# Routed mixture of experts on one core: the conditioning weights gathered by indirect DMA instead of built on chip

## The diff under test

A table laid out beforehand has, for each of the 4 places of an entry in a tile and each subject and channel, a row of 129 numbers: the 32 weights at that place's columns, zeros elsewhere, and the bias. GpSimd fetches with it, by four indirect DMAs of 128 rows for each group, the finished block-diagonal matrices and biases, two or three groups ahead, into a ring of three buffers. The selection on VectorE and TensorE and the spreading go away. An expert's number and the position within it come out of the slot code by 2 VectorE instructions in place of 5. Rounding and splitting of the shared weights move to the end of the first body, and the third and fourth bodies of VectorE and ScalarE are written out in place of a loop. The split of the first two experts' weights moves behind the indices, the rounding of group 3's rows to the end of the fourth body on ScalarE, and its left-over part behind the bodies on GpSimd. The rewritten tail issues the same work for the last two groups.

```diff
+HALF_CAP = CAP / 2 - 0.5
+TO_CAP = 1.5 * 2 ** 23 * CAP
...
-        subj32 = sb("subj32", [P, B + 2 * SPG, 2], BF16)
-        table_sb = sb("table_sb", [P, 2, CW], F32)
-        tab3 = sb("tab3", [P, 2, 3, CW], BF16)
-        tab_left = sb("tab_left", [P, 2, 2, CW], F32)
-        rowdiff = sb("rowdiff", [P, 2, C], BF16)
-        bias = sb("bias", [P, 2, GT], F32)
-        wblk = sb("wblk", [P, 2, GT, P], F32)
-        blocks = sb("blocks", [P, SPT, C], F32)
+        subj_sb = sb("subj_sb", [P, NT], I32)
+        subj_row = sb("subj_row", [P, NT], F32)
+        block_row = sb("block_row", [P, 1], F32)
+        row_base = sb("row_base", [P, 1], F32)
+        sel_row = sb("sel_row", [P, NT], I32)
+        wblk = sb("wblk", [P, WRING, GT, WROW], F32)
...
-            sp.dma_start(subj_sb[:, :], subj.to_broadcast([P, B])).then_inc(s["subj_in"], 16)
-            sp.dma_start(table_sb[:, :, :], table.rearrange("(h p) w -> p h w", p=P)).then_inc(s["table_in"], 16)
+            for j in range(SPT):
+                sp.dma_start(subj_sb[j * C:(j + 1) * C, :], subj[j:j + 1, :].to_broadcast([C, NT])).then_inc(s["subj_in"], 16)
...
+            def gather_weights(g):
+
+                if g == 0:
+                    pool.wait_ge(s["sel_row_done"], 1)
+                wait(pool, s["yrow_done"], (g - WRING + 1) * GT)
+                for q in range(GT):
+                    pool.indirect_dma_start(wblk[:, g % WRING, q, :], None, table,
+                                            bass.IndirectOffsetOnAxis(sel_row[:, g * GT + q:g * GT + q + 1], 0),
+                                            bounds_check=SPT * NSUB * C - 1, oob_is_err=False).then_inc(wblk_in[g % WRING], 16)
+
+            gather_weights(0)
+            gather_weights(1)
             nc.gpsimd.affine_select(out=mark[:, :], in_=mark[:, :], compare_op=ALU.is_equal, fill=0.0,
                                     base=0, pattern=[[-1, P]], channel_multiplier=1)
             nc.gpsimd.affine_select(out=earlier[:, :], in_=earlier[:, :], compare_op=ALU.is_gt, fill=0.0,
                                     base=0, pattern=[[1, P]], channel_multiplier=-1)
-            nc.gpsimd.iota(iota_p[:, :], [[1, 1]], base=0, channel_multiplier=1, allow_small_or_imprecise_dtypes=True)
             nc.gpsimd.iota(dump_p[:, :], [[1, 1]], base=HALF_N, channel_multiplier=1, allow_small_or_imprecise_dtypes=True)
             nc.gpsimd.iota(ids_i[:, :], [[P, NT]], base=-HALF_N, channel_multiplier=1)
-            nc.gpsimd.iota(slot0[:, :], [[CAP, E]], base=UNCHOSEN + 1, channel_multiplier=0,
+            gather_weights(2)
...
             for b in range(NB):
-                shared = b > 0
-                if shared:
+                shared, ahead = 0 < b <= EARLY, b * 2 + WRING
+                if b > 0:
                     carry_of(b * 2 - 1)
+                if shared:
                     left_of_h(b - 1, 0)
                     left_of_h(b - 1, 1)
+                if ahead - 1 < NG and b > 0:
+                    gather_weights(ahead - 1)
+                if b > 0:
                     scores_of(b - 1)
+                if shared:
                     left_of_h(b - 1, 2)
-                left_of_y(b, slot_of(b))
+                if b < EARLY:
+                    left_of_y(b, slot_of(b))
+                if ahead < NG:
+                    gather_weights(ahead)
                 if shared:
                     left_of_h(b - 1, 3)
                     left_of_h(b - 1, 4)
                     left_of_h(b - 1, 5)
                 carry_of(b * 2)
+            left_of_y(EARLY, slot_of(EARLY))
             carry_of(NG - 1)
             scores_of(NB - 1)
...
-                act.wait_ge(s["bias_done"], g + 1)
                 wait(act, y_stored[par], rounds * 16)
                 for q in range(GT):
                     act.wait_ge(s["y_done"], g * 2 + q // 2 + 1)
                     nc.scalar.activation(yrow[:, par, q, :], y_ps[q // 2][:, q % 2, :], ACT.Identity,
-                                         bias=bias[:, par, q:q + 1]).then_inc(s["yrow_done"], 1)
+                                         bias=wblk[:, g % WRING, q, P:WROW]).then_inc(s["yrow_done"], 1)
...
+                if b == 0:
+                    round_shared_weights()
                 if shared:
                     round_h(b - 1, 4)
                     silu(b - 1, 5)
-                if shared:
                     round_h(b - 1, 5)
+                if b > 0:
                     pay(b * 2 - 2, 0)
+                if b == EARLY:
+                    round_y(EARLY, slot_of(EARLY))
...
+                last = nc.vector.memset(block_row[j * C:(j + 1) * C, :], float(j * (NSUB * C - C)))
+            last.then_inc(s["block_row_done"], 1)
+            dve.wait_ge(s["block_row_done"], 1)
+            dve.wait_ge(s["iota_done"], 1)
+            nc.vector.tensor_tensor(row_base[:, :], block_row[:, :], iota_p[:, :], ALU.add).then_inc(s["row_base_done"], 1)
+            dve.wait_ge(s["subj_in"], SPT * 16)
+            nc.vector.tensor_scalar(subj_row[:, :], subj_sb[:, :], float(C), None, ALU.mult).then_inc(s["subj_row_done"], 1)
+            dve.wait_ge(s["subj_row_done"], 1)
+            dve.wait_ge(s["row_base_done"], 1)
+            nc.vector.tensor_tensor(sel_row[:, :], subj_row[:, :], row_base[:, 0:1].to_broadcast([P, NT]),
+                                    ALU.add).then_inc(s["sel_row_done"], 1)
...
-                nc.vector.tensor_scalar(slot_i[:, :, :], s8[:, :, :], -1.0, None, ALU.add).then_inc(s["sloti_done"], 1)
-                dve.wait_ge(s["sloti_done"], r + 1)
-                nc.vector.tensor_scalar(pos_i[:, :, :], slot_i[:, :, :], CAP - 1, None, ALU.bitwise_and)
-                nc.vector.tensor_scalar(exp_i[:, :, :], slot_i[:, :, :], 7, None, ALU.arith_shift_right).then_inc(s["split_done"], 1)
-                dve.wait_ge(s["split_done"], r + 1)
-                nc.vector.tensor_copy(pos_h[:, :, :], pos_i[:, :, :])
-                nc.vector.tensor_copy(exp_h[:, :, :], exp_i[:, :, :]).then_inc(s["code_done"], 1)
+                nc.vector.tensor_scalar(exp_h[:, :, :], s8[:, :, :], TO_CAP, -TO_CAP, ALU.add, ALU.add).then_inc(s["exp_code_done"], 1)
+                dve.wait_ge(s["exp_code_done"], r + 1)
+                nc.vector.scalar_tensor_tensor(pos_h[:, :, :], s8[:, :, :], HALF_CAP, exp_h[:, :, :],
+                                               ALU.add, ALU.subtract).then_inc(s["code_done"], 1)
...
-                build_blocks(first, 0)
-                build_blocks(second, 1)
-                if not shared:
-                    split_shared_weights()
-                if shared:
+                if b > 0:
...
                 choose(first, 0)
-                select(b + 1)
                 shifted_logits(second, 1, b)
+                if b == 0:
+                    split_shared_weights()
                 if shared:
                     add_shared(b - 1)
...
-            for e in range(2):
-                for k in range(KD):
-                    left_of_w(e, e, k)
             indices()
             for e in range(XS):
                 read_index(e, e, 0)
             write_index(0, 0)
+            for e in range(2):
+                for k in range(KD):
+                    left_of_w(e, e, k)
 
             def left_of_x(e, slot):
...
-            def select_weights(g, par):
-
-                pe.wait_ge(s["sel_done"], g + 1)
-                wait(pe, s["ytr_done"], (g - par) * 2)
-                for q in range(GT):
-                    for h in range(2):
-                        for part in range(3):
-                            last = mm(selw_ps[par][:, q, :], sel[:, par, h, q * P:(q + 1) * P], tab3[:, h, part, :],
-                                      start=(h + part == 0), stop=(h + part == 3))
-                last.then_inc(s["selw_done"], 1)
-
             def rows(g, par, rounds):
 
-                pe.wait_ge(s["wblk_done"], g + 1)
+                pe.wait_ge(wblk_in[g % WRING], (g // WRING + 1) * GT * 16)
                 pe.wait_ge(x_in[par], (rounds + 1) * 16)
                 for h in range(2):
                     wait(pe, s["yrow_done"], g * GT + 2 * h - 2)
                     if par == 0:
                         wait(pe, s["zadd_done"], rounds * 2 + h - 3)
                     for q in range(2 * h, 2 * h + 2):
-                        last = mm(y_ps[h][:, q % 2, :], wblk[:, par, q, :],
+                        last = mm(y_ps[h][:, q % 2, :], wblk[:, g % WRING, q, 0:P],
                                   x_all[:, bass.ds(g * GT + q, 1), :].rearrange("p a n -> p (a n)"), start=True, stop=True)
                     last.then_inc(s["y_done"], 1)
...
-                select_weights(first, 0)
-                select_weights(second, 1)
+                rows(first, 0, b)
                 fill(0)
-                rows(first, 0, b)
                 fill(1)
-                if shared:
+                if b > 0:
+                    if b == 1:
+                        pe.wait_ge(s["one_hot_const"], 1)
```

(157 more changed lines are left out.)

61 lines of the change are left out of this document (21 added, 40 removed).

## What the kernel has to compute

```python
y = einsum('bct,bcd->bdt', x, weights[subjects]) + bias[subjects][:, :, None]
xf = y.reshape(4096, 256)
scores = softmax(xf @ gate_w.T)                    # 64 experts
gate_vals, idx = top_k(scores, 6)
pos = running count of rows per expert; keep = pos < 128
xe = xpad[buf]                                     # rows of each expert, 64 x 128 x 256
ye = (silu(xe @ w1.T) * (xe @ w3.T)) @ w2.T        # inner size 176
routed = sum over the six of ye[expert, pos] * keep * gate_val
z = (silu(xf @ sw1.T) * (xf @ sw3.T)) @ sw2.T      # inner size 352
out = x + routed + z
```

## Baseline

| | |
|---|---|
| time, median of 3 runs | 410.01 us (408.29 to 414.08) |
| the profiled execution | 408.79 us, span 407.0 us |
| busy over the span | PE 334.0 us (82%), VectorE 299.5 us (74%), ScalarE 200.8 us, GpSimd 220.0 us |
| first expert's gather starts | 138.49 us |
| mean DMA throughput | 211 GB/s |

### Its profile

The page is one execution under the profiler, slowest core; times in us unless marked ns, Lnnn a source line. Parts: engine busy times, 40 slices in busy tenths (PEclk is TensorE's granted clock), DMA queues, the critical chain, the costliest instruction groups (busy, mean ns, idle before and its releaser), DMA issues. The chain is left out here.

```text
span 407.0 us, 9164 instructions
## 1 busy us (share of the span) xinstructions
PE 334.0 (82%) x2451; PEld 299.7 (74%) x2451; DVE 299.5 (74%) x907; ACT 200.8 (49%) x472; POOL 220.0 (54%) x203
## 2 busy tenths in 40 slices
PE   2879999999925387899998999899999998799810
PEld 1669899899824276787787888788887876689810
DVE  5395999999998366676767786776777686654864
ACT  1735557456542254565554575645565555442300
POOL 5225325335320377887788887888777777460000
PEclk9969999999965579999999999999999999999975
DMA  7856616705308459999998999999999989559997
GB/s 215 274 178 191 204 49 208 234 2 180 105 0 250 145 143 277 242 259 246 228 240 208 266 260 254 237 220 235 260 234 240 242 221 257 124 56 302 315 380 252
DMA packets 62973, 85.77 MB, mean 211 GB/s; under 512 B 9217, under 2 KB 46945, under 8 KB 62945
## 3 DMA queue, kind: packets, MB, share of 16 engines
q1 hardware_dynamic: 50656, 66.53, 52.2%
q0 software_dynamic: 12288, 18.88, 24.1%
HBM read 58.92 MB, written 26.48 MB: 210 GB/s over the span
## 5 line engine op out<-in xcount | busy, mean ns | idle before, releaser
L465 POOL DMA_INDIRECT acc_dram<-front,wi x64 | 104.4, 1632 | 32.8 <-issue 9.5
L456 POOL DMA_INDIRECT back<-rows_dram,ri x64 | 70.4, 1099 | 35.8 <-DVE ri L889 16.6
L883 DVE TENSOR_TENSOR ylo<-w,yhi 128x352 fp32r<-128x352 f32 x128 | 66.5, 521 | 6.9 <-ACT yhi L600 6.3
L1218 PE MATMUL bank<-w,front 88*128 88x256 f32 x256 | 65.8, 379 | 0.6 <-DVE front L945 0.6
L1109 PE MATMUL bank<-yhi,sw13hi 128*128 128x256 f32 (+1 forms) x192 | 56.7, 295 | 1.0 <-DVE hf L799 1.0
L1109 PE MATMUL bank<-yhi,sw13lo 128*128 128x256 f32 (+1 forms) x192 | 54.6, 284 | 0.0
L1109 PE MATMUL bank<-ylo,sw13hi 128*128 128x256 f32 (+1 forms) x192 | 54.3, 283 | 0.0
L1200 PE MATMUL bank<-yhi 128*128 128x352 f32 x128 | 50.9, 397 | 2.2 <-DVE ylo L883 2.1
L600 ACT CAST yhi<-w 128x704 fp32r<-128x704 f32 x64 | 50.6, 792 | 0.0
L1218 PEld LDWEIGHTS bank<-w,front 88*128 88x128 f32 x256 | 45.5, 189 | 4.3 <-issue 0.8
L623 ACT COPY front<-bank 128x256 f32<-128x256 f32 x64 | 23.8, 372 | 42.6 <-PE bank L1218 29.3
(11 more groups left out here) (125 smaller groups left out, 776.3 us busy)
## 6 DMA issues: line engine op xcount, KB each, us to landing
w<-w_t SPq DMA_DIRECT2D x64, 352.0 KB, 4.4
w<-w_t SPq DMA_DIRECT2D x64, 176.0 KB
acc_dram<-zeros SPq DMA_DIRECT2D x13, 512.0 KB, 6.2
x_all<-x SPq DMA_DIRECT2D x8, 512.0 KB, 5.7
rows_dram<-front SPq DMA_DIRECT2D x8, 512.0 KB, 3.2
out<-x_all SPq DMA_DIRECT2D x8, 512.0 KB, 5.8
back<-acc_dram SPq DMA_DIRECT2D x6, 512.0 KB, 7.4
y_all<-acc_dram SPq DMA_DIRECT2D x6, 512.0 KB, 7.9
```

What stands on the lines that cost most here:

```text
L456: pool.indirect_dma_start(xe[:, slot, :], None, rows_dram, bass.IndirectOffsetOnAxis(ri[:, slot, 0:1], 0), bounds_check=N - 1, oob_is_err= ...
L465: pool.indirect_dma_start(acc_dram[a], bass.IndirectOffsetOnAxis(wi[:, slot, 0:1], 0), ey[:, slot, :], None, bounds_check=N + CAP - 1, oob ...
L883: nc.vector.tensor_tensor(w13lo[slot % 2][:, k, :], w13[:, slot, k, :], w13hi[slot % 2].bitcast(F32)[:, k, :], ALU.subtract).then_inc(s["w ...
L1218: last = mm(ey_ps, ehT[0:IH, slot % 2, k, :], w2[:, slot, k, :], start=(k == 0), stop=(k == 1))
```

## On the chip

Change in run time: +2.5%.

The changed kernel took 420.13 us, median of 4 runs (416.75 to 422.16), against 410.43 us: a ratio of 1.0253, 95% interval 1.0211 to 1.0296. It is slower by 9.7 us. The forecast was 403.4 us. In this document medians are of all executions, while ratios and their intervals leave out those that fell in the chip's slower state, so the two can differ a little.

The account below looks back on a forecast made before the run. TensorE was taken to bound the steady bodies and VectorE's chain the stretch behind the last body. 410.0 us before, minus 8.1 us removed (3.4 + 4.7), plus 1.5 us at the start, gave 403.4 us, range 397 to 410.

Parts of the forecast that it names:

- charged 1.5 us net: Start of the routing stage: later first product and later shared-weight split, partly made up, cost 1.5 us net.
- a selection wait that goes: Start: the first selection wait vanishes, which with the third group's earlier product makes up part of the delay; no separate size.
- GpSimd was busy only 2.25 us of 10, so I charge nothing: Steady bodies: the 20 gathers cost GpSimd about 5 us per group but delay nothing, so 0 us charged.
- strongest way to the other side: Gathers queue behind input loads and delay GpSimd's residuals: 6 us at start, 3 us in each of three bodies; 417 us; 0.06.
- The removed work: Routing stage: selection, spreading and slot-code work taken away saves 8.1 us in all, 3.4 plus 4.7 us.
- 3.4 us forecast: Second and third steady bodies: TensorE, the tighter engine, loses 48 small matmuls a pair, saving 2 x 1.7 = 3.4 us.
- 4.7 us forecast: Behind the last body, on VectorE's chain: last selection 2.1, two groups' slot codes 1.6, lag about 1 us saved.
- 0.8 us a group: VectorE's slot codes: estimated 0.8 us saved per group, their first step alone being 537 ns.
- TensorE's share, 1.7 us a body: Steady bodies: each shortens only by the 1.7 us of small matmuls that TensorE loses.

## Afterwards

### Why the prediction was wrong

The main cause of the slowdown: 32 indirect gathers were put on GpSimd, at 1.06 us each and 0.3 us between them, at two places where that delays other engines: ahead of the first product, and inside the bodies (the code for two groups each), where they pushed GpSimd's arithmetic onto VectorE's. With the first three groups' matrices loaded by plain DMAs instead, the kernel took 409.0 us, 11.1 us less than the changed one; with the 20 gathers inside the bodies left out it took 411.9 us, 8.2 us less; without any gather and with both moved splits put back, 403.7 us. The single gains overlap and can't be added, and as ratios to the kernel before, measured beside each, they are 9.6, 8.7 and 14.8 us.

**The start was charged 1.5 us net; it cost 5.85 us.** The prediction put the first product at 13 to 16 us, and it came at 15.37 us, 5.6 us later than before. The failed step is what was set against it. I let the third group's product, which comes before the shared expert now, and a selection wait that goes make up for most of the delay. Nothing of it was made up: the third group's logits came 5.85 us later. The split of the shared weights behind the second group's logits was not hidden either. VectorE reaches it only when the second group's logits are done, and the first shared-expert matmul waited 5.18 us for it. With the split alone put back where it was, the kernel took 415.3 us, 4.9 us less, but the third group's logits still came 3.75 us later than before. So the late first product is the larger part, and the late split seems to hurt only behind it: with plain loads for the first three groups and the split kept late, the third group's logits came at 34.3 us (39.9 us before the change); with no gather at all and the split early, at 40.4 us, where TensorE waited 3.9 us behind the rounding of the shared weights, and ran at its lower clock from 17 to 30 us (mean granted clock 0.51).

**"GpSimd was busy only 2.25 us of 10, so I charge nothing" was the largest error.** That was the quietest stretch of the stage, 80 to 90 us; the stretches on either side had 4.33 and 5.13 us. And a share of busy time says nothing on what waits behind a queue in strict order. Four gathers hold the queue for 5.2 us. What stood behind them was pushed onto two steps of VectorE. The scores slid onto the floor on the logits (the instruction that raises the small ones to a lower bound), which took 1.75 and 1.52 us in two bodies (1.20 and 0.58 us before, 0.29 us undisturbed). Three subtractions slid onto the one-hot of the positions (a comparison that marks each row's place), which took 4.94 and 4.96 us (1.95 and 4.13 us before). TensorE waited 3.8 and 1.7 us for the product that VectorE makes next. By the traces, the gathers inside the bodies cost 6.9 us over these two bodies: 62.26 us with them, 55.39 us without. Moving two of GpSimd's subtractions behind the gathers, with every gather kept, took 4.9 us off the two bodies in the trace, to 57.39 us. The kernel's time, 414.6 us, is 5.5 us lower by the medians but 2.5 us by the ratios to the kernel before, whose intervals overlap. So much of the cost inside the bodies was contention between GpSimd's arithmetic and VectorE, and not the gathers' length. The gathers brought most of it about, but part was there before the change.

The Trainium skill, "SBUF — State Buffer", section "Who interferes with whom", says that VectorE and GpSimd share a pair of ports under an exclusive lock, and that a VectorE instruction with two SBUF inputs contends with a GpSimd one that reads SBUF. The traces agree: the one-hot, with two SBUF inputs, takes 4.94 us beside GpSimd's subtractions and 1.97 us with GpSimd idle. The same section says that tensor_scalar can enter a mode that takes the shared pair, and that of two such instructions the one that issues first holds it while the other blocks fully. Full blocking fits the floor on the logits, a tensor_scalar, which started at 46.65 us and ended at 48.40 us, 0.2 us behind the GpSimd multiplication that ran until 48.22 us. The order does not show in these rows: a gather was being issued when the floor started, but the multiplication started only at 47.16 us, behind the floor. With the shared weights' split put back early, the floor took 3.31 us and ended at 47.86 us, 0.15 us behind GpSimd's last subtraction.

**The forecast's strongest way to the other side came true in size, and only in part by its mechanism.** It gave 6 us at the start and 3 us in each of three bodies, 417 us. Measured were 5.85 us up to the third group's logits and 6.9 us of gathers' cost over two bodies. Behind the seventh group's logits nothing was lost: up to the indices 35.4 us with the gathers and without. It had TensorE and VectorE wait for GpSimd's residuals, but TensorE waited for those only 1.3 us between 20 and 90 us; what cost was the slowing of VectorE. That its total lies near 420 us is partly luck, since the start of the experts, which it left out, lost another 1.9 us. I gave it 0.06 and should have costed it from what runs beside VectorE on GpSimd.

**The removed work: 5.6 us in place of 8.1 us.** The 5.6 us is what the kernel without any gather and with both splits put back gained (4.4 us by the ratio). The parts bear out the mechanism: there the two steady bodies took 2.2 us less than before (3.4 us forecast) and the rest of the routing stage 3.4 us less (4.7 us forecast), while its start came 0.5 us later, with the split early as before the change. One mis-sized term is the slot codes, from which an expert's number and place are read. I took 0.8 us a group from a mean of 537 ns, which contention had stretched: at the end of the stage, where GpSimd is idle, the five old instructions took 0.81 us from first start to the next one-hot and the two new ones 0.44 us. That is 0.37 us a group, or 0.9 of the 1.3 us missing behind the bodies. The 1.2 us missing inside the bodies were forecast from TensorE's share, 1.7 us a body, and no run shows why less was gained.

**The split of the first two experts' weights, which I left out of the sum, cost 1.9 us.** Behind the indices it runs while GpSimd issues the first expert's gather, which took 2.15 us instead of 1.25 us, and the weight loads that it releases go out at the same time. With it put back, the time from the indices to the first expert's rows fell from 7.94 to 5.72 us in the trace (6.05 us in the kernel without gathers, which has it put back too), but the kernel's time fell by 0.5 us only (419.7 us), which the scatter hides.

What stays open: how the first expert's extra delay divides between the longer gather and the loads beside it; why the two bodies gained 1.2 us less than forecast; and how much of the time inside the bodies is the gathers' length itself. Between all gathers with the changed order on GpSimd (57.39 us for two bodies) and no gathers (55.39 us) lie 2.0 us. The interval of the kernel without gathers (0.9775 to 1.0009 of before) does not separate its gain from nothing.

### What to carry to other kernels

Before you move work onto an engine that looks idle, list what stands behind it in that engine's queue, and what each of these will then run beside: four gathers of 1.3 us pushed arithmetic onto stretches of VectorE that it slows. Lookups that the first product needs don't belong in a queue where each takes 1.3 us, if a plain load can do: it brought the first product 8.2 us forward. Work moved later is free only if its consumer isn't the next thing that the bottleneck engine wants, so find that consumer's start on the timeline first, and look again when the start moves: the same late split cost 4.9 us behind a late first product and stood in the kernel with the earliest third logits, 34.3 us, behind an early one.

### What the runs showed of the hardware

- A gather of 128 rows costs GpSimd 1.0 us and 0.3 us before the next one, whether a row has 516 bytes (1.06 us mean) or 1280 bytes (1.09 us mean).
- VectorE's 16-bit comparison of two SBUF operands (four of 128x768) took 1.97 us with GpSimd idle, 2.49 us with gathers and a little GpSimd arithmetic beside it, and 4.94 us beside 3.3 us of GpSimd subtractions. A gather being issued hardly slows it; in these rows GpSimd's tensor operations stretch it by about their own length.
- A small VectorE instruction with one SBUF input (the expert number, L767, 128x32) took 0.18 us alone and 0.62 us while a gather was being issued, ending 0.1 us behind the gather's end.
- After TensorE had waited 5.18 us, its granted clock was at the lower level for the next 3 us. In the kernel with the early split, without that wait, the same matmuls had the full clock. So long a wait isn't needed for the lower level: the kernel before was at it from 25 to 30 us (mean granted clock 0.50), with no wait of TensorE over 1.4 us between 15 and 30 us.
